# Keys of groups 2 to 6 from split weights with transposes, the base bias joined on VectorE, and the mean taken off at the eviction

## The chip, the cores and the metric

One Trainium2 chip, 8 cores. Each core computes one batch row (128 tokens) of the block by itself: there is no traffic between cores, and every core reads all weights. The metric is the device time of the slowest core in microseconds, as a median over runs.

## The reference, cut to what matters

```python
# per core: x [128, 512], ctx [128, 512], mask [128, 128]; 32 heads of 128
xn = layernorm(x)
xr = rmsnorm(xn) * ln_weight
q, k, v = xr @ w_q.T, ctx @ w_k.T, ctx @ w_v.T        # [128, 4096] each, by 32 heads
score = q_h @ k_h.T + position_bias[h]                 # [128, 128] a head
p = softmax(where(mask, score, -inf))
attn = p @ v_h
x = x + tanh(g_xattn) * (xn + attn @ w_out.T)
xc = layernorm(x)
logits = xc @ W_router.T                               # 8 experts, the 2 best are taken
h = (xc @ A.T) * combine                               # rank 16 an expert
x = x + tanh(g_ffn) * (xc @ W_base.T + b_base + 2 * h @ B.T)
```

All inputs are float32. A block of weights below is a 512x512 matrix, 1 MB.

## The kernel before, in words

The 32 heads are worked in 8 groups of 4 (G = 8, LAST = 7). Each group has four blocks of weights: keys, queries, values and output. They come in the order of `BLOCKS`, lines 33 to 36 (keys g, queries g, values g, output g-1), through a ring of 8 buffers `raw`; SP issues all loads in this one order (lines 237 to 245). A buffer is refilled once its block was multiplied or, for a split block, once its lower part was taken (lines 203 to 217).

Weights are multiplied in one of two ways:

- `stationary` (line 566): 16 float32 matmuls of 128x128 with the raw weight as the stationary side. The result comes out turned (channels on partitions), as the score products want it, and waits for nothing but the load.
- `three_passes` (line 588): the weight is split into an upper part (float32r, copied by ScalarE, `upper`, line 308) and a lower part (raw minus upper, by VectorE, `lower_piece`, line 415), each in two pieces of 128x1024. TensorE then runs 12 matmuls of 128x512 (high by high, high by low, low by high). The result has tokens on partitions, so queries need four transposes afterwards.

Before the change all values, all output blocks, the base block and the queries of groups 2 to 6 (`TURNED`) are split; keys of every group and queries of groups 0, 1 and 7 are `stationary`. Split parts live in a ring of three slots; a slot is refilled when the block three places before it in `SPLIT` has been multiplied.

Each engine's program is one list in an order written by hand, and synchronised by semaphores. For one turned group g, TensorE (lines 680 to 697) runs: keys g, transposes of the probabilities of g-1, queries g, attention g-1, transposes of the queries, first half of values g, score products g, second half of values g, output g-1. VectorE (lines 479 to 490) runs: lower parts of values g, eviction of the turned queries, lower part of the attention of g-1, lower parts of output g-1, the scores (bias added, line 442; row maximum, line 445), normalisation (lines 452 and 455), lower parts of queries g+1. ScalarE (lines 361 to 381) does the upper parts, the PSUM copies and the exponentials.

GpSimd adds the mask to each group's position bias (`masked_bias`, line 261), as soon as the bias has landed and the scores of two groups before have been read; in group 1 it also scales the base bias and adds it to the residual (lines 296 and 298). The position bias of a group is loaded behind its values, into one of two buffers; the load waits until the masked bias of two groups before is done (line 222).

At the end, VectorE makes x1 with its row sum (line 509), subtracts the mean in two halves (line 513, `x1c`), TensorE transposes x1c (line 715), VectorE evicts it (line 517), and TensorE multiplies the router and rank-16 weights (line 721) and the base block (line 732). ScalarE squares x1c for the variance (line 403). The routing on VectorE stands in lines 532 to 549.

## Time and profile before

| What | Value |
|---|---|
| Median of 3 runs | 146.12 us (145.87 to 146.16) |
| The profiled execution's own time | 147.22 us |
| Its span, slowest core (core 0) | 145.7 us |
| Spans of the 8 cores | 143.2 to 145.7 us |
| TensorE busy | 135.2 us, 93% |
| VectorE busy | 91.6 us, 63% |
| ScalarE busy | 83.2 us, 57% |
| GpSimd busy | 19.4 us, 13% |
| Moved by DMA | 38.48 MB |

The span runs from the first to the last instruction of one core; the execution's time is 1.5 us longer, with what lies around it. A busy share is an average over a start that waits for loads, a long middle and a short end, which have different limits.

### The profile page before, as it was taken

The numbers are of one execution on the slowest core, as the hardware profiler recorded it, in microseconds if no ns is written. First come the engines' busy times: TensorE is split into PE (matmuls) and PEld (weight loads), VectorE is DVE, ScalarE is ACT, GpSimd is POOL, SyncE is SP. The second block draws the span as 40 slices with busy tenths as digits, with TensorE's granted clock in tenths as the row PEclk, the third lists the DMA queues.
The fourth block names the chain that finished last, engine by engine and source line by source line (L and its number), as shares of the span: only waits on it lengthen the run. The fifth ranks groups of instructions, "written<-read, shape, count | busy, mean of one in ns | idle before, by whom it ended". The sixth has DMA issues, their size and how long they took to land.

```text
span 145.7 us, 2599 instructions; the slowest of 8 cores (143.2 to 145.7 us)
## 1 busy us (share of the span) xinstructions
PE 135.2 (93%) x857; PEld 119.4 (82%) x857; DVE 91.6 (63%) x125; ACT 83.2 (57%) x163; POOL 19.4 (13%) x36
## 2 busy tenths in 40 slices
PE   5459999979998999999999999999999999999892
PEld 6359979977895889888988898889888999867781
DVE  0021534269669786968576957694769447998862
ACT  0500645385296839673977397739763666894410
POOL 2005020076012004000300110030004000000200
PEclk9999999999999999999999999999999999999999
DMA  3999999999999999999999999999999940000002
GB/s 112 138 369 333 339 313 336 326 345 353 333 335 340 353 328 360 331 341 322 347 342 308 347 322 326 299 337 337 342 357 334 327 152 2 0 0 0 4 0 72
DMA packets 7357, 38.48 MB, mean 264 GB/s; under 512 B 1072, under 2 KB 1328, under 8 KB 3248
## 3 DMA queue, kind: packets, MB, share of 16 engines
q1 hardware_dynamic: 7200, 38.18, 79.6%
q8 instruction: 7, 0.11, 0.4%
q10 hardware_dynamic: 144, 0.13, 0.3%
q14 instruction: 6, 0.05, 0.1%
HBM read 38.05 MB, written 0.26 MB: 263 GB/s over the span
## 4 chain that ended last, share of the span: by engine, by line
PE 62%; DMA 16%; DVE 6%; SPq 5%; ACT 5%; issue 3%; DVEq 0%; ACTq 0%
PE bank L590 32%; DMA raw<-in_w_o 16%; PE bank L584 15%; PE bank L645 4%; PE bank L622 4%; PE bank L634 4%; DVE split L417 4%; ACT split L314 3%; SPq L217 2%; PE bank L664 1%; ACT p_sb L332 1%; SPq L223 1%; PE bank L721 1%; PE bank L667 1%; SPq L236 1%
## 5 line engine op out<-in xcount | busy, mean ns | idle before, releaser
L417 DVE TENSOR_TENSOR split<-raw,split 128x1024 fp32r<-128x1024 f32 (+1 forms) x42 | 53.5, 1313 | 12.4 <-ACT split L314 12.2
L314 ACT ACTIVATE split<-raw 128x1024 fp32r<-128x1024 f32 (+1 forms) x44 | 43.4, 1029 | 2.1 <-DMA raw<-in_w_v 1.3
L584 PE MATMUL bank<-ctx_raw,raw 128*128 128x128 f32 x256 | 32.6, 289 | 3.6 <-DMA raw<-in_w_k 3.6
L584 PEld LDWEIGHTS bank<-ctx_raw,raw 128*128 128x128 f32 x256 | 32.2, 205 | 4.4 <-issue 3.8
L590 PE MATMUL bank<-split,ctx_hl 128*128 128x512 f32 x90 | 24.3, 407 | 0.8 <-DVE split L417 0.8
L267 POOL TENSOR_TENSOR bm<-bias_sb,mneg 128x512 f32<-128x512 f32 x8 | 11.3, 1410 | 82.4 <-DMA bias_sb<-in_bias 82.4
L590 PE MATMUL bank<-split,at_hl 128*128 128x512 f32 x84 | 21.1, 396 | 0.2 <-DVE split L417 0.2
L332 ACT ACTIVATE p_sb<-p_sb,nmax 128x128 f32<-128x128 f32 x32 | 12.5, 391 | 11.8 <-DVE nmax L445 11.8
L590 PEld LDWEIGHTS bank<-split,ctx_hl 128*128 128x128 f32 x90 | 15.9, 189 | 3.8 <-issue 1.0
L590 PEld LDWEIGHTS bank<-split,at_hl 128*128 128x128 f32 x84 | 15.5, 188 | 4.1 <-issue 0.9
L590 PE MATMUL bank<-split,x_hl 128*128 128x512 f32 x60 | 15.5, 403 | 0.6 <-DVE split L417 0.6
L590 PEld LDWEIGHTS bank<-split,x_hl 128*128 128x128 f32 x60 | 10.8, 188 | 3.5 <-issue 1.3
L584 PE MATMUL bank<-xt,raw 128*128 128x128 f32 x96 | 11.2, 275 | 0.0
L584 PEld LDWEIGHTS bank<-xt,raw 128*128 128x128 f32 x96 | 11.0, 192 | 0.0
L324 ACT ACTIVATE v_sb<-bank 128x512 f32<-128x512 f32 x8 | 4.7, 592 | 9.2 <-PE bank L590 9.2
L452 DVE RECIPROCAL rinv<-sums 128x4 f32<-128x4 f32 (+1 forms) x9 | 1.6, 173 | 12.9 <-ACT p_sb L332 12.9
L645 PEld LDWEIGHTS bank<-pt_sb,v_sb 128*128 128x128 f32 x64 | 8.2, 191 | 1.2 <-issue 0.7
L634 PEld LDWEIGHTS bank<-kt_sb,qt_sb 128*128 128x128 f32 x64 | 8.3, 191 | 1.1 <-issue 0.5
L645 PE MATMUL bank<-pt_sb,v_sb 128*128 128x128 f32 x64 | 8.7, 277 | 0.3 <-ACT pt_sb L324 0.3
L634 PE MATMUL bank<-kt_sb,qt_sb 128*128 128x128 f32 x64 | 8.5, 276 | 0.0
L484 DVE COPY qt_sb<-bank 128x512 f32<-128x512 f32 x5 | 3.5, 692 | 6.5 <-PE bank L622 6.5
L324 ACT ACTIVATE kt_sb<-bank 128x512 f32<-128x512 f32 x8 | 4.7, 593 | 4.3 <-PE bank L584 4.3
(94 smaller groups left out, 118.0 us busy)
## 6 DMA issues: line engine op xcount, KB each, us to landing
raw<-in_w_q SPq DMA_DIRECT2D x8, 1024.0 KB, 18.2
raw<-in_w_v SPq DMA_DIRECT2D x8, 1024.0 KB, 19.8
raw<-in_w_o SPq DMA_DIRECT2D x8, 1024.0 KB, 19.0
raw<-in_w_k SPq DMA_DIRECT2D x7, 1024.0 KB, 16.6
bias_sb<-in_bias SPq DMA_DIRECT2D x8, 256.0 KB, 20.6
raw<-in_w_k SPq DMA_DIRECT2D x2, 512.0 KB, 7.7
raw<-in_w_base SPq DMA_DIRECT2D x1, 1024.0 KB, 15.2
lora_w<-in_w_lora SPq DMA_DIRECT2D x1, 272.0 KB, 15.5
```

The source lines that it names most:

```text
L217: sp.dma_start(raw[:, n % RAW_RING, :, :], whole.rearrange("p (c n) -> p c n", n=W)).then_inc(raw_in[n % RAW_RING], 16)
L267: pool.tensor_tensor(bm[:, g % 2, :, :], bias_sb[:, g % 2, :, :], spread, ALU.add).then_inc(bm_ok, 1)
L314: act.activation(part_of(n, piece, 0), raw_of(n, piece), ACT.Copy).then_inc(base_upper_ok if n == AT[BASE, 0] else upper_ok, 1)
L324: act.activation(dst, src, ACT.Copy).then_inc(done, 1)
L332: last = act.activation(p_sb[:, cols(k)], p_sb[:, cols(k)], ACT.Exp, bias=nmax[:, k:k + 1], accum_out=sums[:, k:k + 1])
L417: ve.tensor_tensor(part_of(n, piece, 1), raw_of(n, piece), part_of(n, piece, 0).bitcast(F32), ALU.subtract).then_inc(lower_ok, 1)
L484: ve.tensor_copy(qt_sb[:, :], ps_qt[:, :]).then_inc(qt_turned, 1)
L584: mm = pe.matmul(dst[:, cols(h)], raw[:, n % RAW_RING, c, cols(h)], tokens[:, c, :], start=c == 0 and h == 0, stop=c == DC - 1 and h == GH ...
L590: mm = pe.matmul(dst, left[a], right[b], start=first and n == 0, stop=last and n == 2, skip_group_check=True)
L622: last = pe.transpose(dst[:, cols(k)], src[:, cols(k)], ident[:, :])
L634: last = pe.matmul(ps_s_of[n][:, cols(h)], qt_sb[:, cols(h)], kt_sb[:, cols(h)], start=True, stop=True)
L645: last = pe.matmul(ps_at_of[n][:, cols(h)], v_sb[:, cols(h)], pt_sb[:, cols(h)], start=True, stop=True)
```

## The change

- Keys of groups 2 to 6 are split as the queries already were: 12 matmuls into `ps_k`, a copy to `k_sb` by ScalarE, four transposes into `ps_kt`, an eviction to `kt_sb` by VectorE. The transposed queries now go to `ps_k`'s bank. Upper and lower parts of keys g+1 are taken in group g, ScalarE's ahead of the exponentials and VectorE's behind the row maximum.
- In turned groups the pieces of output g-1 are spread: the first upper part ahead of the copy of the queries, the first lower part ahead of the evictions. The exponentials go ahead of the copy of the values, as they did in the other groups.
- The position bias of a group is loaded behind its keys instead of its values (group 0: behind its queries), and masked only after the row maximum of the group before.
- The base bias is scaled and added by one VectorE instruction in group 1, behind the lower parts of keys 2, instead of by two of GpSimd.
- At the end x1 is transposed without its mean taken off. One more float32 matmul makes the negative mean of each token, spread over all partitions; ScalarE copies it, and the eviction of the transposed x1 adds it. ScalarE squares x1 with the negative mean as bias.
- Routing: the second expert's column and its ratio are made by one instruction after the ratio is there.

```diff
 SPLIT = [n for n, (kind, _g) in enumerate(BLOCKS) if kind in (VALUE, OUTPUT, BASE)
-         or kind == QUERY and _g in TURNED]
+         or kind in (KEY, QUERY) and _g in TURNED]
...
-                if kind == VALUE:
+                if n == AT[QUERY, 0]:
+                    load_bias(0)
+                if kind == KEY:
                     load_bias(g)
                     if g == BB_WITH:
                         sp.dma_start(bb[:, :], b_base).then_inc(bb_in, 16)
...
                 pool.wait_ge(bias_in[g % 2], 16 * (g // 2) + 16)
-                if g >= 2:
-
-                    pool.wait_ge(scored, g - 1)
+                if g >= 1:
+
+                    pool.wait_ge(nmax_ok, g)
...
+            pool.tensor_scalar(mean_ident[:, :], ident[:, :], -1.0 / D, 0.0, ALU.mult, ALU.add).then_inc(mean_ident_ok, 1)
...
-                if g == BB_WITH:
-
-                    pool.wait_ge(bb_in, 16)
-                    pool.wait_ge(acc_ok, 1)
-                    pool.tensor_scalar(bb[:, :], bb[:, :], tg[:, 1:2], 0.0, ALU.mult, ALU.add).then_inc(bg_ok, 1)
-                    pool.wait_ge(bg_ok, 1)
-                    pool.tensor_tensor(acc_b[:, :], acc[:, :], bb[:, :], ALU.add).then_inc(acc_b_ok, 1)
...
             for g in range(1, LAST):
                 if g in TURNED:
                     upper(AT[VALUE, g], 0)
-                copy_projection(kt_sb, ps_k, KEY, g, kt_ok)
-                copy_probabilities(g - 1, 0)
-                if g in TURNED:
+                    copy_projection(k_sb, ps_k, KEY, g, k_ok)
+                    copy_probabilities(g - 1, 0)
                     upper(AT[VALUE, g], 1)
+                    upper(AT[OUTPUT, g - 1], 0)
                     copy_projection(q_sb, ps_q, QUERY, g, q_ok)
+                    upper(AT[OUTPUT, g - 1], 1)
+                    attention_upper(g - 1, 0)
...
+                if g + 1 in TURNED:
+                    upper_block(AT[KEY, g + 1])
+                softmax_exp(g, 0)
+                copy_projection(v_sb, ps_v, VALUE, g, v_ok)
                 if g + 1 in TURNED:
                     upper_block(AT[QUERY, g + 1])
...
-            act.wait_ge(x1c_ok, 2)
-            act.activation(y_sb[:, :], x1c[:, :], ACT.Square, accum_out=square[:, :]).then_inc(square_ok, 1)
+            copy(mean_sb[:, :], ps_mean[:, 0:P], mean_ps, 1, mean_ok)
+            act.wait_ge(nmean_ok, 1)
+            act.activation(y_sb[:, :], x1[:, :], ACT.Square, bias=nmean[:, :], accum_out=square[:, :]).then_inc(square_ok, 1)
...
                 lower(AT[VALUE, g])
+                lower_piece(AT[OUTPUT, g - 1], 0)
                 if g in TURNED:
 
-                    ve.wait_ge(qt_ps, TURNED.index(g) + 1)
-                    ve.tensor_copy(qt_sb[:, :], ps_qt[:, :]).then_inc(qt_turned, 1)
+                    copy(kt_sb, ps_kt, kt_ps, TURNED.index(g) + 1, kt_turned)
+                    copy(qt_sb, ps_qt, qt_ps, TURNED.index(g) + 1, qt_turned)
                 attention_lower(g - 1, 0)
-                lower(AT[OUTPUT, g - 1])
+                lower_piece(AT[OUTPUT, g - 1], 1)
                 scores(g, 0)
+                if g + 1 in TURNED:
+                    lower(AT[KEY, g + 1])
+                if g == BB_WITH:
+
+                    ve.wait_ge(bb_in, 16)
+                    ve.wait_ge(acc_ok, 1)
+                    ve.scalar_tensor_tensor(acc_b[:, :], bb[:, :], tg[:, 1:2], acc[:, :], ALU.mult, ALU.add).then_inc(acc_b_ok, 1)
                 normalise(g, 0)
...
-            for own in HALVES:
-                ve.scalar_tensor_tensor(x1c[:, own], total[:, :].to_broadcast([P, D // 2]), -1.0 / D, x1[:, own],
-                                        ALU.mult, ALU.add).then_inc(x1c_ok, 1)
+            ve.tensor_scalar(nmean[:, :], total[:, :], -1.0 / D, None, ALU.mult).then_inc(nmean_ok, 1)
+
+            ve.wait_ge(mean_ok, 1)
             for n in range(2):
                 ve.wait_ge(x1t_ps, n + 1)
-                ve.tensor_copy(x1t[:, slice(*PAIRS[n]), :].rearrange("p c n -> p (c n)"), ps_x1t[n][:, HALVES[n]]).then_inc(x1t_ok, 1)
+                ve.tensor_tensor(x1t[:, slice(*PAIRS[n]), :], ps_x1t[n][:, HALVES[n]].rearrange("p (c n) -> p c n", n=P),
+                                 mean_sb[:, :].unsqueeze(1).to_broadcast([P, 2, P]), ALU.add).then_inc(x1t_ok, 1)
...
                 if g in TURNED:
-                    queries(g)
-                else:
-                    stationary(QUERY, g)
-                attention(g - 1, 0)
-                if g in TURNED:
+                    projection(KEY, g)
+                    probabilities(g - 1, 0)
+                    projection(QUERY, g)
+                    pe.wait_ge(k_ok, TURNED.index(g) + 1)
+                    transposes(ps_kt, k_sb, kt_ps)
+                    attention(g - 1, 0)
                     pe.wait_ge(q_ok, TURNED.index(g) + 1)
                     transposes(ps_qt, q_sb, qt_ps)
...
-            keep_clock(5, ps_qt, ident)
+            keep_clock(3, ps_kt, ident)
+            pe.wait_ge(mean_ident_ok, 1)
+            pe.wait_ge(x1_ok, 1)
+
+            pe.matmul(ps_mean[:, 0:P], total[:, :].to_broadcast([P, P]), mean_ident[:, :], start=True, stop=True).then_inc(mean_ps, 1)
             for n in range(2):
-                pe.wait_ge(x1c_ok, n + 1)
-                transposes(ps_x1t[n], x1c, x1t_ps, PAIRS[n])
-            keep_clock(2, ps_qt, ident)
+                transposes(ps_x1t[n], x1, x1t_ps, PAIRS[n])
+            keep_clock(2, ps_kt, ident)
```

## Rows read from the trace of the kernel before

**Rows 1.** The page: busy time of each engine, then the chain by engine

```profile
PE 135.2 (93%) x857; PEld 119.4 (82%) x857; DVE 91.6 (63%) x125; ACT 83.2 (57%) x163; POOL 19.4 (13%) x36
...
PE 62%; DMA 16%; DVE 6%; SPq 5%; ACT 5%; issue 3%; DVEq 0%; ACTq 0%
```

**Rows 2.** The chain in order of time (start us, us, what): the middle groups

```profile
55.39 3.57 PE bank L584 x32
...
70.19 3.57 PE bank L584 x32
73.76 0.44 PE bank L622 x4
74.19 2.81 PE bank L590 x12
...
77.89 0.58 PE bank L622 x4
...
84.89 3.57 PE bank L584 x32
...
114.41 3.57 PE bank L584 x32
```

**Rows 3.** Timeline of one middle group (start us, us, engine, line): VectorE and ScalarE

```profile
71.62 3.49 DVE L417 TENSOR_TENSOR split<-raw,split 128x1024 fp32r<-128x1024 f32 x3
...
78.57 0.69 DVE L484 COPY qt_sb<-bank 128x512 f32<-128x512 f32 x1 [1.36 <-PE bank L622]
79.18 0.68 DVE L434 TENSOR_TENSOR at_hl<-bank,at_hl 128x512 fp32r<-128x512 f32 x1
...
82.05 0.68 DVE L442 TENSOR_TENSOR p_sb<-bank,bm 128x512 f32<-128x512 f32 x1
...
82.83 0.69 DVE L445 TENSOR_REDUCE nmax<-p_sb 128x4 f32<-128x512 f32 x1
...
83.61 0.40 ACT L332 ACTIVATE p_sb<-p_sb,nmax 128x128 f32<-128x128 f32 x1 [0.77 <-DVE nmax L445]
...
85.17 2.94 ACT L314 ACTIVATE split<-raw 128x1024 fp32r<-128x1024 f32 x3
85.36 0.18 DVE L452 RECIPROCAL rinv<-sums 128x4 f32<-128x4 f32 x1 [1.85 <-ACT p_sb L332]
85.65 0.75 DVE L455 SCALAR_TENSOR_TENSOR p_sb<-p_sb,allowed,rinv 128x512 f32<-128x512 f32 x1
```

**Rows 4.** Timeline, lower parts while GpSimd masks a bias

```profile
109.19 3.45 DVE L417 TENSOR_TENSOR split<-raw,split 128x1024 fp32r<-128x1024 f32 x2
...
110.06 1.51 POOL L267 TENSOR_TENSOR bm<-bias_sb,mneg 128x512 f32<-128x512 f32 x1 [12.07 <-DMA bias_sb<-in_bias]
```

**Rows 5.** Timeline of the start: values 1 and output 0 land

```profile
29.23 2.00 ACT L314 ACTIVATE split<-raw 128x1024 fp32r<-128x1024 f32 x2 [1.33 <-DMA raw<-in_w_v]
29.96 1.28 POOL L267 TENSOR_TENSOR bm<-bias_sb,mneg 128x512 f32<-128x512 f32 x1 [10.78 <-DMA bias_sb<-in_bias]
...
33.05 2.01 ACT L314 ACTIVATE split<-raw 128x1024 fp32r<-128x1024 f32 x2 [0.73 <-DMA raw<-in_w_o]
...
38.29 0.69 DVE L445 TENSOR_REDUCE nmax<-p_sb 128x4 f32<-128x512 f32 x1
```

**Rows 6.** The chain in order of time: second half of queries 2

```profile
45.87 1.64 PE bank L590 x6
```

**Rows 7.** The page, DMA issues: KB each, median us from issue to landing

```profile
raw<-in_w_q SPq DMA_DIRECT2D x8, 1024.0 KB, 18.2
```

**Rows 8.** Timeline of the end, from x1 to the rank-16 product

```profile
135.63 0.76 DVE L513 SCALAR_TENSOR_TENSOR x1c<-total,x 128x256 f32<-128x256 f32 x2
...
136.72 0.76 DVE L517 COPY x1t<-bank 128x256 f32<-128x256 f32 x2 [0.33 <-PE bank L622]
...
137.29 1.17 PE L721 MATMUL bank<-lora_w,x1t 128*128 128x136 f32 x8
...
141.45 0.28 ACT L324 ACTIVATE hwt<-bank 128x128 f32<-128x128 f32 x1 [2.06 <-PE bank L731]
```

More of the change, by code:

```diff
@@ L104, in flamingo_block @@
         bm = sb("bm", [P, 2, GH, P])
-        kt_sb, q_sb, qt_sb, v_sb = [sb(n, [P, W]) for n in ("kt_sb", "q_sb", "qt_sb", "v_sb")]
+        k_sb, kt_sb, q_sb, qt_sb, v_sb = [sb(n, [P, W]) for n in ("k_sb", "kt_sb", "q_sb", "qt_sb", "v_sb")]
         p_sb = sb("p_sb", [P, W])
@@ L115, in flamingo_block @@
         x1 = sb("x1", [P, D])
-        x1c = sb("x1c", [P, D])
-        total, square, tgr, gap, ratio, share = [sb(n, [P, 1]) for n in ("total", "square", "tgr", "gap", "ratio", "share")]
+        mean_ident, mean_sb = sb("mean_ident", [P, P]), sb("mean_sb", [P, P])
+        total, nmean, square, tgr, gap, ratio, share = [
+            sb(n, [P, 1]) for n in ("total", "nmean", "square", "tgr", "gap", "ratio", "share")]
         x1t = sb("x1t", [P, DC, P])
@@ L129, in flamingo_block @@
         y_sb = sb("y_sb", [P, D])
[L131 removed]
+        ps_k, ps_q, ps_v, ps_s, ps_pt, ps_at, ps_o, ps_kt = [
             stack.enter_context(nc.psum_tensor(f"bank{n}", [P, W], F32)) for n in range(8)]
[L134 removed]
+        ps_s_of, ps_pt_of, ps_at_of = (ps_s, ps_k), (ps_pt, ps_q), (ps_at, ps_kt)
+        ps_qt = ps_k
         ps_xt = ps_s, ps_pt
         ps_x1t = ps_k, ps_q
+        ps_mean = ps_s
         ps_lora, ps_hwt, ps_y = ps_at, ps_pt, (ps_v, ps_s)
@@ L161, in flamingo_block @@
             sem(n) for n in ("bm_ok", "scored", "nmax_ok", "exp_ok", "inv_ok", "p_ok")]
-        x1_ok, x1c_ok, x1t_ps, square_ok, rstd1_ok, tgr_ok = [
-            sem(n) for n in ("x1_ok", "x1c_ok", "x1t_ps", "square_ok", "rstd1_ok", "tgr_ok")]
+        x1_ok, nmean_ok, mean_ps, x1t_ps, square_ok, rstd1_ok, tgr_ok = [
+            sem(n) for n in ("x1_ok", "nmean_ok", "mean_ps", "x1t_ps", "square_ok", "rstd1_ok", "tgr_ok")]
+        mean_ident_ok, mean_ok = sem("mean_ident_ok"), sem("mean_ok")
         x1t_ok, x1t_hi_ok, x1t_lo_ok = sem("x1t_ok"), sem("x1t_hi_ok"), sem("x1t_lo_ok")
@@ L414, in _, with copy @@
         def _(ve):
+            def copy(dst, src, ready, count, done):
+                ve.wait_ge(ready, count)
+                ve.tensor_copy(dst[:, :], src[:, :]).then_inc(done, 1)
             def lower_piece(n, piece):
@@ L541, in _ @@
             link(ve.tensor_scalar(first[:, :], expert[:, :], top_f[:, 0:1], None, ALU.is_equal), wait=False)
-            link(ve.tensor_scalar(second[:, :], expert[:, :], top_f[:, 1:2], None, ALU.is_equal), wait=False)
             ve.wait_ge(ratio_ok, 1)
-            link(ve.tensor_scalar(share[:, :], ratio[:, :], 1.0, 1.0 / SCALING, ALU.add, ALU.mult))
-            link(ve.scalar_tensor_tensor(comb[:, :], second[:, :], ratio[:, 0:1], first[:, :], ALU.mult, ALU.add), wait=False)
-            link(ve.reciprocal(share[:, :], share[:, :]))
+            link(ve.tensor_scalar(share[:, :], ratio[:, :], 1.0, 1.0 / SCALING, ALU.add, ALU.mult), wait=False)
+            link(ve.tensor_scalar(second[:, :], expert[:, :], top_f[:, 1:2], ratio[:, 0:1], ALU.is_equal, ALU.mult))
+            link(ve.reciprocal(share[:, :], share[:, :]), wait=False)
+            link(ve.tensor_tensor(comb[:, :], second[:, :], first[:, :], ALU.add))
             spread = comb[:, :].unsqueeze(2).to_broadcast([P, E, R])
@@ L611, in values, with projection @@
                     mm.then_inc(block_used, 1)
-            def queries(g):
-                n = AT[QUERY, g]
+            def projection(kind, g):
+                n = AT[kind, g]
+                dst, tokens = (ps_q, x_hl) if kind == QUERY else (ps_k, ctx_hl)
                 for c in range(DC):
                     wait_split(n, c)
-                    mm = three_passes(ps_q[:, :], (x_hl[:, 0, c, :], x_hl[:, 1, c, :]), right(n, c), c == 0, c == DC - 1)
+                    mm = three_passes(dst[:, :], (tokens[:, 0, c, :], tokens[:, 1, c, :]), right(n, c), c == 0, c == DC - 1)
                 mm.then_inc(block_used, 1)
@@ L625, in score_products @@
             def score_products(g):
-                pe.wait_ge(kt_ok, g + 1)
                 if g in TURNED:
+                    pe.wait_ge(kt_turned, TURNED.index(g) + 1)
                     pe.wait_ge(qt_turned, TURNED.index(g) + 1)
                 else:
-                    pe.wait_ge(qt_ok, sum(k not in TURNED for k in range(g + 1)))
+                    own = sum(k not in TURNED for k in range(g + 1))
+                    pe.wait_ge(kt_ok, own)
+                    pe.wait_ge(qt_ok, own)
                 for n in range(len(parts(g))):
@@ L685, in _ @@
                 if g in TURNED:
-                    queries(g)
-                else:
-                    stationary(QUERY, g)
-                attention(g - 1, 0)
-                if g in TURNED:
+                    projection(KEY, g)
[4 more added lines that the diff above has]
+                    attention(g - 1, 0)
                     pe.wait_ge(q_ok, TURNED.index(g) + 1)
                     transposes(ps_qt, q_sb, qt_ps)
+                else:
+                    stationary(KEY, g)
+                    probabilities(g - 1, 0)
+                    stationary(QUERY, g)
+                    attention(g - 1, 0)
                 if g < LAST:
```

19 lines of the change are left out of this document (7 added, 12 removed).

## The prediction

> **What bounds the kernel now.** I read the page first: TensorE is busy 93% of the span, VectorE 63%, ScalarE 57%, and the chain that ended last lies on TensorE for 62% and on a transfer for 16% [rows 1]. The chain in order of time splits this in two. Up to about 45.9 us the chain runs over loads, ScalarE and VectorE; then it is TensorE without a gap through the middle groups. There one group follows the next at 14.70 us (70.19 to 84.89), and the four groups from keys 3 to keys 7 take 114.41 - 55.39 = 59.02 us [rows 2]. So an edit in the middle is worth what it takes from TensorE's list, as long as VectorE keeps up; an edit near 40 us is paid in VectorE's time; one at the end is paid along the chain of small steps there.
>
> **TensorE in the middle.** Float32 keys of a group cost 3.57 us. The split queries, which have the form that the keys get, cost 2.81 us, and four transposes 0.58 us [rows 2]. So keys cost 2.81 + 0.58 = 3.39 us: 0.18 us less, and the period becomes 14.52 us. This is a small gain: most of what the cheaper passes give, the transposes take back.
>
> **VectorE in the middle.** Now count its list for one turned group, from start to start [rows 3]. A lower part is 3.49 / 3 = 1.16 us, and there are eight instead of six (keys g+1 are new): 9.3. An eviction is 79.18 - 78.57 = 0.61, and there are two: 1.2. Lower part of the attention 0.6. Adding the bias to the scores 82.83 - 82.05 = 0.78, row maximum about 0.6. Reciprocal 0.29, normalising 0.67. Sum 13.5 us, under 14.52. But GpSimd's masking of the bias now begins when the row maximum is done, and just then VectorE starts the lower parts of the next keys. Where these two met, two lower parts took 3.45 us instead of 2 x 1.16 = 2.33, and the masking went on 1.51 us [rows 4]: 1.1 us lost by VectorE. With it the list is 14.6 us, a little over TensorE's 14.52. VectorE then sets the period, with no slack: the lower part of queries g+1 comes about 0.1 us late for TensorE in each group. I take 14.6 us for the three periods between keys 3 and keys 6, and 14.52 for the one from keys 6 to keys 7, in which VectorE has no keys and queries to split: 43.8 + 14.5 = 58.3, a gain of 0.7 us. Bounds: 0.9 (TensorE alone: 59.02 - 4 x 14.52), and nothing or a loss of 0.3, if the waits between VectorE's instructions are not all covered.
>
> The rows show about 1.1 us for a meeting. The Trainium skill ("SBUF — State Buffer", section "Who interferes with whom") has a VectorE instruction with two inputs in SBUF and a GpSimd one that reads SBUF fully block each other. By that rule alone a meeting would cost the masking's whole undisturbed time, some 1.3 us, each period would be about 0.2 us longer, and the total about 0.7 us more (three periods and the start).
>
> ScalarE's list for a group grows by two upper parts of 2.94 / 3 = 0.98 us. Eight of them, five copies of about 0.5, and the exponentials 85.17 - 83.61 = 1.56 make 11.9 us [rows 3]. They fit. The exponentials run beside the lower parts of the keys, which cover them (1.56 against 3.4). If that cover were gone, VectorE would wait as it does now, 1.85 us [rows 3], and each period would grow by about as much.
>
> **The start.** Here the change pays. The bias of group 1 and the base bias, 512 KB, now go ahead of queries 1 and values 1. Between the landing of values 1 (29.23) and of output 0 (33.05) lay 1.5 MB [rows 5], so 0.5 MB take 1.3 us, and values 1 land near 30.7. The weights behind these biases keep their place. From there:
>
> - ScalarE: two upper parts to 32.7, copy of the queries and upper part of the attention to 33.7, output 0 to 34.7 and 35.7.
> - VectorE: first part of output 0 from 34.8 to 36.0, attention 36.6, second part 37.7, add and maximum to 39.1. The old maximum ended at 38.29 + 0.69 = 38.98 [rows 5]. GpSimd's masking of bias 1 (at 29.96) and its two instructions on the base bias are no longer beside these lower parts, which is why 1.3 us late at the load is 0.1 us late here.
> - Then, new and in front of the normalisation: lower parts of keys 2, 2.33, with a meeting 1.1; base bias 0.7 (as the normalising instruction, of the same shape, 0.67); reciprocal and normalising 0.96. That is 44.2. Lower parts of queries 2 to 45.4 and 46.5.
> - TensorE: keys 2 from about 40.4, their second half waits for 42.6, then to 44.1; transposes; first half of queries 2 from 45.5; its second half ends at 48.3, where before it ended at 45.87 + 1.64 = 47.51 [rows 6]. Then the transposes of keys 2, 0.58.
>
> So TensorE is 0.8 + 0.6 = 1.4 us later when it gets to attention 1, and from there its list runs through to keys 3 as before. Bounds: 0.3 if no meeting takes place (1.1 less), 2.0 if values 1 land half a microsecond later still and the new instructions don't close up. I take 1.4, since every term has its row.
>
> Two smaller edits at the start. SP now stands at the load of bias 2 until the bias of group 0 is masked, with queries 2 and all that follows queued behind; a block takes 18.2 us from issue to landing [rows 7], so the transfers ahead cover it. Without this cover it would cost what SP waits. GpSimd's one new instruction on the identity lies before it has anything to wait for.
>
> **The end.** Before, from the start of the first half of x1c (135.63) to the first rank-16 product (137.29) it is 1.66 us [rows 8]. Now TensorE starts on x1 itself at about 135.7: the mean, one float32 matmul, 3.57 / 16 = 0.22 us; ScalarE's copy of it as the copy of hwt, 0.28 [rows 8], with 0.1 for each of three handovers, to 136.5. The transposes (0.29 a pair) are done before that. The eviction, now an addition, 0.4 as the old one, and the product starts near 137.0: 0.3 us gained. ScalarE's square moves up by as much; behind it ScalarE still waits 2.06 us for hwt [rows 8], which covers the copy that it now has more. The routing has as many steps in line as before, its last longer by under 0.1 us. Bounds: nothing, if the copy of the mean comes late behind other handovers, and 0.5.
>
> **The sum.** +1.4 - 0.7 - 0.3 = +0.4 us. It is made against the profiled execution: span 145.7, own time 147.22, which stands 1.1 above the median of the runs. I carry the difference over to the median: 146.12 + 0.4 = 146.5 us.
>
> **Rivals.**
>
> First, TensorE sets the pace after all, and the kernel is **faster**. The one mechanism is the meeting on VectorE. If the masking does not cost VectorE anything where it now runs (it fell beside a wait or an instruction that it doesn't hinder), the start costs 0.3 instead of 1.4, the middle gives 0.8, the end 0.3: 146.12 - 0.8 = 145.3. For it: VectorE's own list, 13.5 us, is a full microsecond under TensorE's. Against it: the masking is released by the very instruction that stands directly ahead of the lower parts. It decides at about 1.0 us a meeting: below that, the list fits into TensorE's 14.52.
>
> Second, VectorE becomes the bound by more than its sum, since ScalarE, VectorE and TensorE now hand work round in a ring: maximum, exponentials, upper parts of queries and values, lower parts, evictions, scores. Its terms are near 14 us, and a wait at every handover could bring the period to 15.0. Three periods lose 0.3 each where I count a gain of 0.7: 146.5 + 1.6 = 148.1. For it: no engine has slack left to absorb a late one. Against it: in rows 3 each handover takes 0.1 us or so.
>
> Third, the two sides cancel and nothing can be measured (0.2%, 0.3 us, is about what a measurement of this kernel can tell from no change). That takes only one of the 1.1 us losses at the start not occurring.
>
> **How the numbers follow.** My case, 146.1 to 147.0, gets 0.50: of it 0.37 slower by over 0.2% and 0.13 within. The faster rival 0.31, of which 0.28 by over 0.2%. The ring 0.11, all slower. The rest, 0.08, is for cancelling by sums that I don't see: 0.05 within and 0.03 faster. Together faster 0.31, same 0.21, slower 0.48. The range holds my case and the faster rival and part of the way to the ring: 145.1 to 147.5. My case's own range is 146.1 to 147.0.
>
> **What would show it.** Right: lower parts of keys in pairs of about 3.4 us with a masking inside them; keys 2 starting near 40.4 us with a gap before their second half; attention 1 on TensorE about 1.4 us later; periods of 14.6 us with TensorE waiting a tenth for the lower part of the queries; the rank-16 product 1.4 us behind the end of x1 instead of 1.7. Wrong: pairs of 2.3 us, periods of 14.5 with TensorE's chain unbroken (the first rival), periods near 15 with waits on lower parts of values or on the evictions (the second), or values 1 landing where they did.

## The result, and the profile after

The changed kernel takes 147.42 us as a median of 18 executions (146.93 to 148.15); the kernel before took 146.70 in 18 beside it (145.70 to 148.05). The ratio is 1.0063, 95% interval 1.004 to 1.0087: slower by some 0.9 us, where 0.4 was forecast.

The page of the kernel after: span, busy time of each engine (to be read against [rows 1]), and the chain by engine.

```profile
span 146.5 us, 2503 instructions; the slowest of 8 cores (144.0 to 146.5 us)
...
PE 132.8 (91%) x775; PEld 113.5 (77%) x775; DVE 106.1 (72%) x140; ACT 92.1 (63%) x174; POOL 18.9 (13%) x35
...
PE 31%; DVE 23%; DMA 16%; issue 12%; ACT 9%; SPq 6%; DVEq 0%; ACTq 0%
```

TensorE has 2.4 us less to do than before and VectorE 14.5 us more. In the chain TensorE's share fell from 62% to 31%, and VectorE's rose from 6% to 23%: the second engine now sets part of the pace.

Where the time went is read best by landmarks that every kernel here has. The table takes from the traces the first score product of a group ("S1" is that of group 1), x1 (the start of VectorE's instruction that makes it) and the end of y. Each entry is the median over the cores. Cores with a mean granted clock under 0.95 are left out, since their periods are longer whatever the kernel (16.33 us in e2, where the others take 14.25), and a ratio stands only where enough executions without such cores are left. "Span" is the median span of the cores kept, over all executions, "ratio" that of the times to the kernel before, with its 95% interval. The kernel before, executed again beside each set of runs, kept its median span of 143.8.

```
kernel                     S1    S1-S2  S2-S3 S3-S4 S4-S5 S5-S6  x1-y    y    span   ratio
before                    33.39  15.40  14.71 14.75 14.71 14.70  8.80 141.94 143.8
after                     33.95  17.11  14.36 14.36 14.36 14.73  8.87 143.11 145.1  1.0063 (1.004-1.0087)
e1_tail                   33.48  17.05  14.35 14.36 14.36 14.73  8.93 142.83 144.75   -
e2_no_meeting             33.67  16.25  14.33 14.25 14.24 14.25  8.86 141.41 143.4    -
e3_base_bias_late         33.24  16.27  14.42 14.36 14.36 14.37  8.87 141.57 143.4    -
e4_keys2_raw              33.58  15.99  14.40 14.36 14.36 14.36  8.76 141.39 143.4  0.9959 (0.992-0.9997)
e5_old_routing            33.78  16.78  14.36 14.35 14.36 14.73  8.87 142.75 144.8  1.0079 (1.0036-1.0122)
e6_bias_loads_only        32.98  15.96  14.71 14.71 14.71 14.71  8.80 142.08 144.1  0.9993 (0.9956-1.0029)
b1_keys2_raw_no_meeting   33.27  15.70  14.24 14.25 14.24 14.25  8.73 140.14 142.3    -
b2_biases_behind_values   33.30  16.03  14.24 14.25 14.24 14.24  8.72 140.19 142.4  0.9908 (0.9872-0.9944)
c1_masking_2_later        33.25  15.43  14.28 14.25 14.24 14.25  8.73 139.92 142.1  0.9925 (0.9895-0.9954)
c2_square_behind          33.78  16.90  14.37 14.36 14.36 14.73  9.36 143.52 145.5    -
c3_both                   33.52  15.83  14.27 14.25 14.24 14.24  9.47 141.43 143.05 0.9944 (0.9906-0.9982)
```

From S6 to x1 all thirteen take 25.5 us. So the change lost 0.56 + 1.71 = 2.27 us up to S2 (2.15 by the medians of S2 itself), won 58.87 - 57.81 = 1.06 from S2 to S6, and lost 0.07 at the end: about 1.2 in the median core. From slowest core to slowest core of the two profiled executions the end of y moved from 143.57 to 144.23. The timed 0.9 lies between.

**The start.** Timeline of the kernel after, its slowest core (core 7), to be read against [rows 5, 6]; columns: start, us, engine, line, operation, tiles, and in brackets the idle time before with what ended it.

```profile
30.66 2.00 ACT L316 ACTIVATE split<-raw 128x1024 fp32r<-128x1024 f32 x2 [3.16 <-DMA raw<-in_w_v]
...
34.17 2.01 ACT L316 ACTIVATE split<-raw 128x1024 fp32r<-128x1024 f32 x2 [0.54 <-DMA raw<-in_w_o]
...
39.00 0.69 DVE L454 TENSOR_REDUCE nmax<-p_sb 128x4 f32<-128x512 f32 x1
39.60 3.45 DVE L426 TENSOR_TENSOR split<-raw,split 128x1024 fp32r<-128x1024 f32 x2
...
39.83 2.14 POOL L274 TENSOR_TENSOR bm<-bias_sb,mneg 128x512 f32<-128x512 f32 x1 [15.41 <-DVE nmax L454]
...
40.96 1.64 PE L608 MATMUL bank<-split,ctx_hl 128*128 128x512 f32 x6 [0.55 <-DVE split L426]
...
42.97 0.74 DVE L504 SCALAR_TENSOR_TENSOR acc_b<-bb,tg,acc 128x512 f32<-128x512 f32 x1
...
43.20 1.64 PE L608 MATMUL bank<-split,ctx_hl 128*128 128x512 f32 x6 [0.59 <-DVE split L426]
...
45.94 3.04 PE L608 MATMUL bank<-split,x_hl 128*128 128x512 f32 x12 [0.51 <-DVE split L426]
...
49.25 1.06 PE L667 MATMUL bank<-pt_sb,v_sb 128*128 128x128 f32 x8
```

The reader sees the meeting: the maximum ends at 39.69 and releases both the masking (39.83) and the row of lower parts, and the pair takes 3.45 us, as in [rows 4]. TensorE gets keys 2 in two halves, with 0.59 us between them, and queries 2 from 45.94.

**The middle.** Timeline of the kernel after, core 7, one period.

```profile
83.34 3.46 DVE L426 TENSOR_TENSOR split<-raw,split 128x1024 fp32r<-128x1024 f32 x2
...
83.57 2.15 POOL L274 TENSOR_TENSOR bm<-bias_sb,mneg 128x512 f32<-128x512 f32 x1 [12.22 <-DVE nmax L454]
...
85.74 2.96 PE L608 MATMUL bank<-split,ctx_hl 128*128 128x512 f32 x12
...
86.73 0.17 DVE L461 RECIPROCAL rinv<-sums 128x4 f32<-128x4 f32 x1
...
87.00 0.75 DVE L464 SCALAR_TENSOR_TENSOR p_sb<-p_sb,allowed,rinv 128x512 f32<-128x512 f32 x1
...
87.66 5.76 DVE L426 TENSOR_TENSOR split<-raw,split 128x1024 fp32r<-128x1024 f32 x5
...
88.54 0.60 PE L642 MATMUL bank<-ident,p_sb 128*128 128x128 f32 x4
...
89.03 3.05 PE L608 MATMUL bank<-split,x_hl 128*128 128x512 f32 x12
...
91.92 0.60 PE L642 MATMUL bank<-ident,k_sb 128*128 128x128 f32 x4
...
92.35 1.06 PE L667 MATMUL bank<-pt_sb,v_sb 128*128 128x128 f32 x8
...
93.34 0.69 DVE L422 COPY kt_sb<-bank 128x512 f32<-128x512 f32 x1
```

Start to start, keys cost 88.54 - 85.74 = 2.80 and their transposes 92.35 - 91.92 = 0.43. The busy row of one such period (period, its length, then busy time and count of PE, PEld, DVE, ACT, POOL, then granted clock, DMA share, GB/s), first of the kernel after, core 7:

```profile
66.35:80.72 14.37, 14.37 (x78) 12.06 (x77) 14.16 (x16) 11.89 (x23) 2.15 (x1) 1.00 1.00 335
```

and of the kernel before, core 0:

```profile
65.00:79.71 14.71, 14.71 (x94) 13.03 (x93) 10.42 (x13) 10.22 (x20) 1.28 (x1) 1.00 1.01 331
```

VectorE went from 10.42 to 14.16 busy of a period of 14.37, with its instructions end to end.

**The end.** Timeline of the kernel after, core 7, to be read against [rows 8].

```profile
135.37 0.75 DVE L526 SCALAR_TENSOR_TENSOR x<-bank,tg,acc 128x512 f32<-128x512 f32 x1 [0.49 <-PE bank L689]
...
136.27 0.46 PE L742 MATMUL bank<-mean_ident,total 128*128 128x128 f32 x2 [0.41 <-DVE x L526]
...
136.83 0.28 ACT L326 ACTIVATE mean_sb<-bank 128x128 f32<-128x128 f32 x1 [3.32 <-PE bank L742]
...
137.00 0.71 ACT L408 ACTIVATE y_sb<-x,nmean 128x512 f32<-128x512 f32 x1
...
137.28 0.76 DVE L534 TENSOR_TENSOR x1t<-bank,mean_sb 128x256 f32<-128x256 f32 x2 [0.89 <-PE bank L642]
...
137.85 1.16 PE L750 MATMUL bank<-lora_w,x1t 128*128 128x136 f32 x8 [0.23 <-DVE x1t L534]
...
138.07 0.72 ACT L326 ACTIVATE x1t_hl<-x1t 128x256 fp32r<-128x256 f32 x2 [0.27 <-DVE x1t L534]
...
139.16 2.71 PE L608 MATMUL bank<-split,x1t_hl 128*128 128x256 f32 x21
```

### The profile page after: what moved, and what is told of

It is laid out like the page before. It is cut to its first block, busy times and chain, and to the rows that moved or that the text cites. A ratio compares the mean times of both kernels' runs of the same rounds, so it can differ in the third digit from the quotient of the medians.

```text
span 146.5 us, 2503 instructions; the slowest of 8 cores (144.0 to 146.5 us)
## 1 busy us (share of the span) xinstructions
PE 132.8 (91%) x775; PEld 113.5 (77%) x775; DVE 106.1 (72%) x140; ACT 92.1 (63%) x174; POOL 18.9 (13%) x35
## 4 chain that ended last, share of the span: by engine, by line
PE 31%; DVE 23%; DMA 16%; issue 12%; ACT 9%; SPq 6%; DVEq 0%; ACTq 0%
PE bank L608 17%; DMA raw<-in_w_o 16%; DVE split L426 14%; PE bank L602 5%; ACT split L316 4%; PE bank L667 3%; ACT p_sb L334 3%; PE bank L642 2%; PE bank L656 2%; SPq L222 2%; DVE at_hl L443 2%; DVE p_sb L451 2%; SPq L241 1%; DVE nmax L454 1%; PE bank L686 1%
## 5 line engine op out<-in xcount | busy, mean ns | idle before, releaser
L426 DVE TENSOR_TENSOR split<-raw,split 128x1024 fp32r<-128x1024 f32 (+1 forms) x52 | 65.5, 1305 | 13.5 <-ACT split L316 13.3
L316 ACT ACTIVATE split<-raw 128x1024 fp32r<-128x1024 f32 (+1 forms) x54 | 53.5, 1037 | 4.2 <-DMA raw<-in_w_v 3.2
L608 PE MATMUL bank<-split,ctx_hl 128*128 128x512 f32 x150 | 39.5, 403 | 3.1 <-DVE split L426 3.1
L608 PEld LDWEIGHTS bank<-split,ctx_hl 128*128 128x128 f32 x150 | 27.0, 189 | 9.3 <-issue 4.1
L274 POOL TENSOR_TENSOR bm<-bias_sb,mneg 128x512 f32<-128x512 f32 x8 | 14.2, 1779 | 85.1 <-DVE nmax L454 84.5
L602 PE MATMUL bank<-ctx_raw,raw 128*128 128x128 f32 x96 | 13.1, 300 | 3.7 <-DMA raw<-in_w_k 3.7
L602 PEld LDWEIGHTS bank<-ctx_raw,raw 128*128 128x128 f32 x96 | 12.8, 215 | 4.1 <-issue 3.9
L608 PE MATMUL bank<-split,x_hl 128*128 128x512 f32 x60 | 15.2, 403 | 0.8 <-DVE split L426 0.8
L464 DVE SCALAR_TENSOR_TENSOR p_sb<-p_sb,allowed,rinv 128x512 f32<-128x512 f32 (+1 forms) x9 | 6.2, 693 | 1.3 <-DVE rinv L461 0.5
L451 DVE TENSOR_TENSOR p_sb<-bank,bm 128x512 f32<-128x512 f32 (+1 forms) x9 | 5.7, 630 | 1.4 <-PE bank L656 1.4
L454 DVE TENSOR_REDUCE nmax<-p_sb 128x4 f32<-128x512 f32 (+1 forms) x9 | 5.6, 628 | 0.9
## 6 DMA issues: line engine op xcount, KB each, us to landing
lora_w<-in_w_lora SPq DMA_DIRECT2D x1, 272.0 KB, 14.6
```

The lines of the kernel that those rows point to most:

```text
L274: pool.tensor_tensor(bm[:, g % 2, :, :], bias_sb[:, g % 2, :, :], spread, ALU.add).then_inc(bm_ok, 1)
L316: act.activation(part_of(n, piece, 0), raw_of(n, piece), ACT.Copy).then_inc(base_upper_ok if n == AT[BASE, 0] else upper_ok, 1)
L426: ve.tensor_tensor(part_of(n, piece, 1), raw_of(n, piece), part_of(n, piece, 0).bitcast(F32), ALU.subtract).then_inc(lower_ok, 1)
L451: ve.tensor_tensor(p_sb[:, own], ps_s_of[n][:, own], bm[:, g % 2, heads, :].rearrange("p h k -> p (h k)"), ALU.add).then_inc(scored, 1)
L454: ve.tensor_reduce(nmax[:, heads], p_sb[:, own].rearrange("p (h k) -> p h k", k=P), AX.X, ALU.max, negate=True).then_inc(nmax_ok, 1)
L464: ve.scalar_tensor_tensor(own, own, allowed[:, 0:1], rinv[:, heads].unsqueeze(2).to_broadcast([P, part[1] - part[0], P]), ALU.mult, ALU.mu ...
```

## The experiments

All but e6 start from the kernel after. Their values are in the table above.

**e1_tail** puts the old end back and keeps the rest, the new order of the routing too:

```diff
-pe.matmul(ps_mean[:, 0:P], total[:, :].to_broadcast([P, P]), mean_ident[:, :], ...)
+ve.scalar_tensor_tensor(x1c[:, own], total[:, :].to_broadcast([P, D // 2]), -1.0 / D, x1[:, own], ...)
 ...
-ve.tensor_tensor(x1t[...], ps_x1t[n][...], mean_sb[...], ALU.add)
+ve.tensor_copy(x1t[...], ps_x1t[n][...])
```

> The changed kernel with the end as it was (x1c in two halves, no mean product, no addition at the eviction); all else changed. Reading of the changed trace: the end gained nothing, since from the start of x1 to the end of y it takes 8.87 us on every core against 8.80 before. So 0.07 us faster than the changed kernel, x1 to y back at 8.80, and still about 0.8 us slower than before (ratio about 1.006). The theory of the prediction, that the new end gives 0.3 us: 0.3 us slower than the changed kernel, 1.2 us slower than before.

x1 to y is 8.93, where 8.80 was expected, against 8.87 with the new end and 8.80 before. So the new end is not what made the kernel slower. How much of the 0.06 us between the two is its own is taken up below, under the end.

**e2_no_meeting** releases the masking of groups 2 to 7 earlier, when the second lower part of output g-2 is done, so that it runs beside the addition of the bias and the row maximum:

```diff
-                if g >= 1:
-
-                    pool.wait_ge(nmax_ok, g)
+                if g == 1:
+                    pool.wait_ge(nmax_ok, 1)
+                if g >= 2:
+                    pool.wait_ge(nmax_ok, g - 1)
+                    pool.wait_ge(lower_ok, split_count(AT[OUTPUT, g - 2], 1))
```

> The changed kernel, but GpSimd masks the bias of groups 2 to 7 when the second lower part of output g-2 is done, so beside the addition of the bias and the row maximum (1.4 us, which have at most one input in SBUF besides PSUM) and not beside the lower parts of the keys. Theory of the meeting: the pair of lower parts of keys 2 takes 2.35 us instead of 3.45, score products 1 to 2 fall from 17.1 to 16.0 us, and the kernel is about 1.1 us faster than the changed one, 0.2 us faster than before; the period of the middle stays at 14.36, since TensorE sets it. Rival, the load order: the loss comes from values 1 landing 1.3 us later, carried through to the end; then the pair gets shorter and the total by under 0.3 us, as VectorE only waits longer for something else.

Timeline of e2, core 0 (lower parts are L428 there):

```profile
38.28 1.31 POOL L276 TENSOR_TENSOR bm<-bias_sb,mneg 128x512 f32<-128x512 f32 x1 [12.47 <-DVE split L428]
38.84 0.69 DVE L456 TENSOR_REDUCE nmax<-p_sb 128x4 f32<-128x512 f32 x1
39.44 2.36 DVE L428 TENSOR_TENSOR split<-raw,split 128x1024 fp32r<-128x1024 f32 x2
...
44.75 1.06 ACT L318 ACTIVATE split<-raw 128x1024 fp32r<-128x1024 f32 x1 [1.10 <-DMA raw<-in_w_v]
```

The pair is back at 2.36 and the masking at 1.31. From the end of the row maximum of group 1 to attention 1 on TensorE it is 8.48 us, where the kernel after takes 9.57: the whole meeting, 1.09, is gone. S1 to S2 falls by 0.86 only: from attention 1 to S2 it is now 2.74 to 4.08 us, where the kernel after takes 2.73 on seven cores, and it is longest on cores 0 and 3, where ScalarE stands 1.10 us for values 2. The Trainium skill ("SBUF — State Buffer", section "Who interferes with whom") says that a VectorE instruction with at most one input in SBUF, outside its 2-port modes, does not contend with GpSimd; the bias is added to scores that stand in PSUM, and beside it the masking takes its undisturbed time: the trace agrees. In the middle the period falls from 14.36 to 14.25. The expectation that it stays, since TensorE sets it, missed: in the kernel after VectorE sets it. Both stages speak against the rival, the load order, which allowed under 0.3 us in all: the median span fell by 1.7.

**e3_base_bias_late** loads the base bias with keys 5 and joins it in group 6:

```diff
-BB_WITH = 1
+BB_WITH = 6
+BB_LOAD = 5
```

> The changed kernel, but the base bias is loaded with keys 5 instead of keys 1 and joined in group 6 instead of group 1. Theory of VectorE's list in front of the normalisation: 0.7 us off score products 1 to 2 (17.1 to 16.4), and besides 256 KB less ahead of values 1, which land 0.6 us earlier, of which some 0.3 us reach score products 1; in all 1.0 us faster than the changed kernel, same as before. Rival, the load order alone: score products 1 come 0.6 us earlier and the step from 1 to 2 stays at 17.1.

S1 comes 0.2 to 0.7 us earlier than in the four kernels with an unchanged start (33.48 to 33.95), and S1 to S2 is 0.84 shorter than in after: about the 0.74 of the instruction at 42.97 and a little more. The rival, by which that step was to stay at 17.1, fell. The span is 1.7 shorter, where 1.0 was expected; the step S5 to S6 gives 0.36 of it, which was not expected (last section).

**e4_keys2_raw** multiplies keys 2 the old way; groups 3 to 6 stay as changed:

```diff
+TURNED_K = range(3, G - 1)
...
-         or kind in (KEY, QUERY) and _g in TURNED]
+         or kind == QUERY and _g in TURNED or kind == KEY and _g in TURNED_K]
```

> The changed kernel, but keys 2 are multiplied in float32 from the raw weight as before; keys 3 to 6 split. Theory of VectorE's list: the lower parts of keys 2 (2.33 us) and the meeting there (1.1) leave the way to the normalisation, only the exponentials (1.6 us) stand in it again; score products 1 to 2 fall from 17.1 to about 15.5 us, the middle keeps 14.36, and the kernel is 1.6 us faster than the changed one, 0.7 us faster than before (ratio 0.995). Rival, the load order: score products 1 to 2 fall by less than 0.5 us, since the late values 1 still set the start.

Timeline of e4, core 0:

```profile
40.57 0.75 DVE L468 SCALAR_TENSOR_TENSOR p_sb<-p_sb,allowed,rinv 128x512 f32<-128x512 f32 x1 [0.51 <-DVE rinv L465]
...
43.63 1.06 ACT L317 ACTIVATE split<-raw 128x1024 fp32r<-128x1024 f32 x1 [1.48 <-DMA raw<-in_w_v]
```

From the end of the row maximum to attention 1 it is 7.53 us in the median core, as in the kernel before (7.51). S1 to S2 is 1.12 shorter, less than forecast, again with ScalarE waiting for values 2. Still this single undoing makes a kernel that is not slower than before (0.992 to 0.9997). Keys 2 from split weights cost more at the start than they save.

**e5_old_routing** takes back the new order of the routing's small instructions alone:

```diff
+            link(ve.tensor_scalar(second[:, :], expert[:, :], top_f[:, 1:2], None, ALU.is_equal), wait=False)
             ve.wait_ge(ratio_ok, 1)
-            link(ve.tensor_scalar(share[:, :], ratio[:, :], 1.0, 1.0 / SCALING, ALU.add, ALU.mult), wait=False)
-            link(ve.tensor_scalar(second[:, :], expert[:, :], top_f[:, 1:2], ratio[:, 0:1], ALU.is_equal, ALU.mult))
-            link(ve.reciprocal(share[:, :], share[:, :]), wait=False)
-            link(ve.tensor_tensor(comb[:, :], second[:, :], first[:, :], ALU.add))
+            link(ve.tensor_scalar(share[:, :], ratio[:, :], 1.0, 1.0 / SCALING, ALU.add, ALU.mult))
+            link(ve.scalar_tensor_tensor(comb[:, :], second[:, :], ratio[:, 0:1], first[:, :], ALU.mult, ALU.add), wait=False)
+            link(ve.reciprocal(share[:, :], share[:, :]))
```

> The changed kernel with the old order of the routing alone (the second expert's column ahead of the wait for the ratio). Theory: the new end gives 0.06 us and the new routing takes 0.13, since the run with the old end and the new routing had 8.93 us from x1 to the end of y, against 8.87 with both new and 8.80 with both old. So here 8.74 us from x1 to the end of y, all other steps as in the changed kernel. Rival, the routing is covered (as the prediction had it): 8.87.

x1 to y is 8.87 in both: the theory that the routing costs 0.13 fell.

**e6_bias_loads_only** is the kernel before with the biases loaded behind the keys, where the change has them, and the masking released beside the scores as in e2:

```diff
+                if n == AT[QUERY, 0]:
+                    load_bias(0)
+                if kind == KEY:
+                    load_bias(g)
                 if kind == VALUE:
-                    load_bias(g)
```

> The kernel before with two edits alone: the position biases are loaded behind the keys (group 0 behind its queries), the base bias still behind values 1; and GpSimd masks groups 2 to 7 once the second lower part of output g-2 is done, beside the scores. Keys, base bias and end are as before. Theory of the meeting: the one core of the kernel before that took 16.3 us from score products 1 to 2, where the other seven took 14.8 to 15.5, lost it to a masking beside the second lower part of queries 2; so here all cores lie at 15.2 to 15.6, the middle stays at 14.71, score products 1 come within 0.3 us of before, and the slowest core is 0.5 us earlier. Rival: that core's late step came from its loads; then such a core appears here too.

S1 comes 0.41 earlier, but S1 to S2 becomes 15.96 instead of 15.40, and the time stays (0.9956 to 1.0029). It was to remove the wait at the lower parts of queries 2, and on every core TensorE takes queries 2 in one run; but bias 2 now goes ahead of values 2, and on core 2 ScalarE stood 1.98 us for these at 45.14. The expectation missed: a load moved ahead of one block only moved the wait. Two cores still take 16.45 from S1 to S2, so this run by itself does not decide what made core 0 late before the change; the two timelines in the next section do.

**b1_keys2_raw_no_meeting** joins e2, e3, e4 and e5.

> The changed kernel with four edits together: keys 2 raw, the base bias loaded with keys 5 and joined in group 6, the masking beside the scores, the old order of the routing. If the terms are those of the single runs: score products 1 at 33.2 us, 1 to 2 no less than about 15.9, since values 2 land at 43.5 (ScalarE waited for them in the run with keys 2 raw), middle 14.25, x1 to y 8.74: about 2.3 us faster than the changed kernel, 1.4 faster than before (ratio 0.99). If the list of VectorE were the only limit at the start: 1 to 2 at 15.0 and another 0.9 faster.

S1 to S2 is 15.70, and S2 stands at 48.91, 0.20 us from before (48.71): these parts make up 1.95 of the 2.15 lost. Undone one at a time (e2, e3, e4) they moved S2 by 0.9, 1.1 and 1.2, which sums to 3.2. They overlap: where keys 2 have no lower parts, there is no meeting at them either. From the end of the row maximum to attention 1 the kernel after takes 9.57, without the meeting 8.48 (e2), without the base bias 8.92 (e3), without the split keys 2 7.53 (e4), and with all undone 7.52, as before.

**b2_biases_behind_values** is b1 with biases 1 and 2 loaded behind the values again, so that bias 2 no longer goes ahead of values 2:

```diff
+                if kind == VALUE and g in (1, 2):
+                    load_bias(g)
                 if kind == KEY:
-                    load_bias(g)
+                    if g >= 3:
+                        load_bias(g)
...
-                if g == 1:
-                    pool.wait_ge(nmax_ok, 1)
-                if g >= 2:
+                if g == 2:
+                    pool.wait_ge(scored, 1)
+                if g >= 3:
```

> As the last one, but the biases of groups 1 and 2 are loaded behind their values, as before, and masked as soon as they land (group 2: and scores 0 are read); groups 3 to 7 as in the last one. Theory of the loads: values 1 and 2 land 0.75 us earlier than there, score products 1 to 2 take 15.2 to 15.4 instead of 15.9, but the masking of group 1 meets the lower parts of values 1, which costs score products 1 up to 1.1 us on a core where these are late. Net about 0.3 us faster than the last one, or the same if the meeting takes it back.

Timeline of b2, core 4:

```profile
41.30 1.28 POOL L281 TENSOR_TENSOR bm<-bias_sb,mneg 128x512 f32<-128x512 f32 x1 [11.82 <-DMA bias_sb<-in_bias]
41.48 6.73 DVE L436 TENSOR_TENSOR split<-raw,split 128x1024 fp32r<-128x1024 f32 x5 [0.39 <-ACT split L323]
...
43.81 3.05 PE L619 MATMUL bank<-split,x_hl 128*128 128x512 f32 x12 [0.86 <-DVE split L436]
```

Values 2 are in time, but bias 2 now lands just ahead of the lower parts of queries 2, and TensorE waits 0.86 for the first of them. S1 to S2 is 16.03, above the 15.2 to 15.4 expected. The time is 0.9908 of before (0.9872 to 0.9944): 1.3 us faster than before.

**c1_masking_2_later** is b2 with the masking of bias 2 held until the lower parts of queries 2 are done (one more wait on `lower_ok`).

> The run with the biases of groups 1 and 2 behind their values, with one edit: GpSimd masks the bias of group 2 only when the second lower part of queries 2 is done, not as soon as the bias has landed. There the masking (41.30 us on core 4) came just ahead of the first lower part of queries 2, which took 2.2 us, and TensorE waited 0.86 for it. Theory of the meeting: it is moved to the lower parts of values 2, which have room; score products 1 to 2 fall from 16.0 to 15.2 us, the rest as there, so about 0.8 us faster than that run and 2.2 us faster than before (ratio 0.985). Rival, the loads or ScalarE set that step anyway: 16.0 stays.

S1 to S2 is 15.43, 0.6 less than in b2, which this meeting had cost; 15.2 and a ratio of 0.985 were expected. By time (0.9895 to 0.9954) c1 can't be told from b2; both beat both kernels, by some 1.2 us the one before and, by the ratios to that one, 2 the one after.

**c2_square_behind** puts ScalarE's square behind the two upper parts of x1t. 

> The changed kernel, but ScalarE squares x1 behind the two upper parts of the transposed x1 instead of ahead of them. Theory of the end: the new end gains nothing because the square stands between the copy of the mean and the upper parts, so the base product starts 3.79 us after x1 (before: 3.57), though the rank-16 product starts as early as it can. Here the base product starts about 3.5 after x1, and x1 to y takes 8.6 to 8.75 us instead of 8.87. Rival: the lower parts on VectorE or the routing set the end: 8.87 stays, or it gets longer as the ratio comes later.

 **c3_both** does the same in c1. 

> Both edits of the two runs ahead of it together: score products 1 to 2 at 15.2, x1 to y at 8.6 instead of 8.72; 2.3 us faster than before (ratio 0.984). If the square comes too late for the routing here, x1 to y is above 8.8.

Timeline of c2, core 0:

```profile
136.76 0.75 ACT L326 ACTIVATE x1t_hl<-x1t 128x256 fp32r<-128x256 f32 x2 [0.69 <-DVE x1t L534]
...
137.86 2.71 PE L608 MATMUL bank<-split,x1t_hl 128*128 128x256 f32 x21
...
139.50 0.29 ACT L413 ACTIVATE ratio<-gap,rstd 128x1 f32<-128x1 f32 x1 [1.22 <-DVE first L559]
...
141.18 0.30 PE L760 MATMUL bank<-ident,hw 128*128 128x128 f32 x1 [0.62 <-DVE hw L566]
```

The base product starts 137.86 - 134.34 = 3.52 behind x1, where it was 3.79, but x1 to y becomes 9.36, where 8.6 to 8.75 was expected; the rival, a later ratio, is what happened. The square feeds the ratio of the two best experts; that now comes late, and TensorE waits 0.62 us for `hw`. In c3 it is 9.47, and 8.73 in c1. The square's place in the change was right.

## Why the prediction was wrong in size

**The start, +1.4, was mis-sized: it is +2.15 in the median core.** The step that failed is the level that the sum starts from: [rows 6], where queries 2 end at 45.87 + 1.64 = 47.51, are of core 0, and there TensorE waited for the second half of queries 2, as it did on no other core. The order of events was as worked out: values 1 at 30.66 (30.7 forecast), the pair at 3.45, keys 2 in two halves (40.4 and 42.6 forecast, 40.96 and 43.20 measured), queries 2 at 45.94 (45.5), attention 1 at 49.25 (48.9). These times are of core 7, the slowest, whose loads came late: output 0 landed there at 34.09, on the other cores at 31.74 to 33.65. In the median core output 0 landed at 32.86, before the change at 32.71, and the row maximum ended at 38.46, before at 38.34: 0.12 later, where 0.1 was forecast. From there to attention 1 I had 48.9 - 39.1 = 9.8, and all eight cores take 9.56 to 9.58. So for this stretch the kernel after was forecast to within 0.3. The kernel before takes 47.34 - 38.98 = 8.36 for the same stretch on core 0, but 7.51 to 7.58 on the seven others (45.89 - 38.38 = 7.51 on core 1): 0.85 us that the sum took for a part of the level. Timeline of the kernel before, core 0:

```profile
42.25 5.74 DVE L417 TENSOR_TENSOR split<-raw,split 128x1024 fp32r<-128x1024 f32 x4 [0.40 <-ACT split L314]
...
43.27 1.37 POOL L267 TENSOR_TENSOR bm<-bias_sb,mneg 128x512 f32<-128x512 f32 x1 [7.90 <-DMA bias_sb<-in_bias]
...
45.87 1.64 PE L590 MATMUL bank<-split,x_hl 128*128 128x512 f32 x6 [0.62 <-DVE split L417]
...
47.34 1.05 PE L645 MATMUL bank<-pt_sb,v_sb 128*128 128x128 f32 x8
```

The same work of the same kernel on core 1:

```profile
37.69 0.69 DVE L445 TENSOR_REDUCE nmax<-p_sb 128x4 f32<-128x512 f32 x1
...
41.65 5.75 DVE L417 TENSOR_TENSOR split<-raw,split 128x1024 fp32r<-128x1024 f32 x4 [0.39 <-ACT split L314]
...
43.02 3.03 PE L590 MATMUL bank<-split,x_hl 128*128 128x512 f32 x12
43.23 1.94 POOL L267 TENSOR_TENSOR bm<-bias_sb,mneg 128x512 f32<-128x512 f32 x1 [8.46 <-DMA bias_sb<-in_bias]
...
45.89 1.05 PE L645 MATMUL bank<-pt_sb,v_sb 128*128 128x128 f32 x8
```

The masking starts at the same time on both, when its bias lands, and the four lower parts take as long. On core 0 the meeting falls on the second lower part of queries 2, which takes 2.33 us instead of 1.22 and for which TensorE is waiting; on core 1 VectorE is 0.6 us further, the part of 2.33 is the first one of values 2, and TensorE gets both halves of queries 2 in one run of twelve. S1 to S2 takes 16.26 on core 0 and 14.76 to 15.45 on the seven others. So before the change the meeting at queries 2 held up TensorE on one core in eight, and after it the meeting at keys 2 does so on all. My baseline held a wait that the other cores didn't have. That the meeting is 1.1 us was right: with e2 the stretch up to attention 1 loses 9.57 - 8.48 = 1.09.

**The middle, -0.7, is -1.06.** Its mechanism was right: VectorE sets the period, and TensorE waits a tenth for the lower part of the queries. That wait is not printed as idle; it shows as the start of queries 0.49 behind that of the transposes ahead (88.54 to 89.03), and in b1, without the meeting, the same distance is 0.35. The sizes were off on both engines. VectorE's list, start to start, is 14.36 and not 14.6: the two lower parts with the meeting 86.73 - 83.34 = 3.39 where I took 3.43, five others 93.34 - 87.66 = 5.68 and the eighth 1.15 where I took 6 x 1.16 = 6.96, the rest nearly as counted. TensorE's list is 14.25 and not 14.52 (the period without a meeting): the transposes cost 0.43 where I took the chain's 0.58 [rows 2], which goes up to the last one's end and so counts what the next instruction overlaps; the rest of the difference is spread over small steps, 0.1 of it at the attention. One step, S5 to S6, gave nothing (14.73), since VectorE stood idle in it (last section).

**The end, -0.3, is +0.07.** The step that failed is the price of the mean's product: it takes 0.46 us in two records, not 0.22, which I had taken as a sixteenth of a stream; its handovers are as long as forecast or longer. So the rank-16 product starts 2.48 behind the start of x1, 1.73 behind its end, where 1.4 was forecast. Before, it started 137.29 - 134.76 = 2.53 behind the start of x1, so 0.05 was gained there. The loss lies on the path to the base product, which was not worked out: the upper parts of x1t start at 138.07, after ScalarE stood idle for 0.27 us, though the half of x1t that the first of them needs was done at 137.70. In e4 ScalarE has the same order, the mean's copy, the square, the upper parts, without a gap. Timeline of e4, core 0, where x1 starts at 133.07:

```profile
135.50 0.75 ACT L327 ACTIVATE x1t_hl<-x1t 128x256 fp32r<-128x256 f32 x2
...
136.62 2.71 PE L613 MATMUL bank<-split,x1t_hl 128*128 128x256 f32 x21
```

There the base product starts 3.55 behind x1, against 3.79 after and 3.57 before, and x1 to y takes 8.76. So it is this idle time, not the square, that made a gain of 0.04 into a loss of 0.07. Without it the new end gives 0.04 (e4) to 0.07 (b1, with the old routing, 8.73), still far from 0.3. In e1 ScalarE stands idle for 0.19 us between the two upper parts, so the 0.06 between e1 and after compares two ends that both have such a gap.

**The rivals.** That the meeting costs nothing did not occur. In the ring, waits at every handover were to bring 15.0: TensorE has no such waits, and the period is 14.36. My case for the sign, VectorE's time near 40 us against TensorE's in the middle, is what happened; the loss was larger than the term by 0.75 and the gains differ by 0.36 one way and 0.37 the other. That these two cancel is chance.

## What to carry to other kernels

Take the level before the change from all cores, not from the slowest alone: where one core in eight already has a wait that the change brings to all, the other seven lose the whole of it. Where work moves to an engine near its limit, sum its list from start to start for one period, and do the start of the kernel separately, as there each new instruction lies on the path; here leaving keys 2 out (e4) kept the middle's period and took more than half of the loss at S2 away (49.63 against 50.86 and, before, 48.71). Here the masking cost VectorE nothing beside two instructions with at most one input in SBUF (e2), and 1.1 us beside those with two.

## What the runs showed of the hardware

- The meeting is close to one after the other: 2.35 us of lower parts and 1.28 of masking take 3.45 together, with the masking stretched to 2.14. On core 7 of after the first lower part takes 1.22, as alone, the second 2.32; the masking begins inside the first and ends inside the second. By the exclusive lock that the Trainium skill ("SBUF — State Buffer", section "Who interferes with whom") describes they would take 2.35 + 1.28 = 3.63, an estimate; the trace agrees to within 0.2.
- VectorE stood idle for 0.47 us between two instructions, the second of which needs only what the first had written by 101.26. Timeline of the kernel after, core 7, VectorE in group 5:

```profile
101.09 0.17 DVE L461 RECIPROCAL rinv<-sums 128x4 f32<-128x4 f32 x1
...
101.73 0.75 DVE L464 SCALAR_TENSOR_TENSOR p_sb<-p_sb,allowed,rinv 128x512 f32<-128x512 f32 x1 [0.47 <-DVE rinv L461]
```

  In other groups the gap between the two is 0.1 (86.73 + 0.17 to 87.00). It is there on every core in after, e1, e5 and c2, always at this instruction, and makes S5 to S6 14.73. It is there in e2 too, but S5 to S6 stays at 14.25, as TensorE sets the period there. In e3 it is gone; in e4, with a shorter list ahead, 0.51 us stand at the same pair of instructions in group 1 (above). So in these runs it goes with the place in the list of instructions and not with the core. ScalarE has a like gap of 0.27 us ahead of `x1t_hl` (138.07 above) in after, e2, e3 and e5, which e4, b1, b2 and c1 don't have, and their x1 to y is 8.72 to 8.76. What causes either was not tried and stays open.
